# Exponentials with a bias from PSUM in the second attention block of a two-layer fused kernel

### What does this kernel compute?

```python
def step(carry, kv):
    o, m, l = carry
    kj, vj = kv
    s = jnp.einsum('bhnqd,bhkd->bhnqk', qb, kj) * scale
    m_new = jnp.maximum(m, s.max(axis=-1))
    p = jnp.exp(s - m_new[..., None])
    alpha = jnp.exp(m - m_new)
    l_new = alpha * l + p.sum(axis=-1)
    o_new = (alpha[..., None] * o + jnp.einsum('bhnqk,bhkd->bhnqd', p, vj)) / l_new[..., None]
    return ((o_new, m_new, l_new), None)
(o, _, _), _ = jax.lax.scan(step, (o0, m0, l0), (kb, vb))
```

### Which lines change?

In block 1, VectorE no longer subtracts. ScalarE takes each group's exponential straight from PSUM, with minus the row's maximum over all 256 keys as its bias, four instructions of 128x256 in place of one of 128x1024. The factors `al` become exp(running maximum of the block minus row maximum), and the running sum is a plain scan, held at 2^-120 or above. The exponential of the factors goes behind the four others. TensorE's scores of a pair wait for the first two exponentials of the pair before (`g_eh`) and no longer for a subtraction (`g_d`).

```diff
--- before.py
+++ after.py
@@ -43,6 +43,7 @@
 NSCALE, NFLOOR, NBIAS = float(2.0 ** 24), float(2.0 ** -62), float(12 * np.log(2.0))
 MASKED = -1.0e30
 BIG = float(np.finfo(np.float32).max)
+TINY = float(2.0 ** -120)
 
 
 C_G, C_B, C_B2, C_B1A, C_B1G, C_QS, C_QSR, C_KS, C_KSR, NV = 0, 1, 2, 3, 6, 9, 10, 11, 12, 13
@@ -122,6 +123,7 @@
         mx = sb("mx", [P, 2, 16])
         bm = sb("bm", [P, 2, 16])
         LIM = sb("LIM", [P, 16])
+        RUN = sb("RUN", [P, 16])
         sm = sb("sm", [P, 2, 16])
         rq = sb("rq", [P, 4, 4])
         nb = sb("nb", [P, 2, 4])
@@ -234,6 +236,8 @@
         g_w = sem("g_w")
         g_f = sem("g_f")
         g_dl = sem("g_dl")
+        g_nb = sem("g_nb")
+        g_eh = sem("g_eh")
         g_cp = sem("g_cp")
         g_pn = sem("g_pn")
         g_tp = sem("g_tp")
@@ -402,7 +406,7 @@
         OPS, BEHIND = 14, 8
         WEIGHTS_FROM, WEIGHTS_PER_STEP = 4, 2
         WEIGHTS_ABS, WEIGHTS_SIGN = (1, 7), (6, 13)
-        ZEROED = 7
+        ZEROED = 9
 
         def steps(e, base, stages, beside=None):
 
@@ -1000,7 +1004,10 @@
                     e.wait_ge(s_pz, ZEROED)
                 e.wait_ge(g_qev, FIRST + n + 1)
 
-                e.wait_ge(g_d, FIRST + 2 * n - k)
+                if k == 0:
+                    e.wait_ge(g_d, FIRST + 2 * n)
+                elif t:
+                    e.wait_ge(g_eh, t)
                 for j in range(2):
                     for h in range(2):
                         r = slice(h * DH, (h + 1) * DH)
@@ -1090,7 +1097,7 @@
             def exps(t, n):
 
                 p = t % 2
-                e.wait_ge(g_d if k else g_mx, FIRST + (2 * n + 2 if k else n + 1))
+                e.wait_ge(g_nb if k else g_mx, n - PAIRS + 1 if k else FIRST + n + 1)
                 e.wait_ge(g_pn, FIRST + n - 1)
                 e.wait_ge(g_w, FIRST + n - 1)
                 if k == 0:
@@ -1101,10 +1108,14 @@
                     i.then_inc(g_exp, 1)
                 else:
                     a, d = (v[:, p, :].rearrange("p (g k) -> p g k", k=4)[:, :, 1:4] for v in (al, dl))
+                    for g in range(4):
+                        h, j = divmod(g, 2)
+                        i = e.activation(pe_[:, p, g * S:(g + 1) * S], PS[:, score_bank(k, n, h), j * S:(j + 1) * S],
+                                     ACT.Exp, bias=nb[:, p, g:g + 1], scale=DH ** -0.5)
+                        if g == 1:
+                            i.then_inc(g_eh, 1)
                     e.wait_ge(g_dl, n - PAIRS + 1)
-                    e.activation(a, d, ACT.Exp, scale=DH ** -0.5)
-                    e.activation(pe_[:, p, :], s1[:, p, :], ACT.Exp,
-                                 scale=DH ** -0.5).then_inc(g_exp, 1)
+                    e.activation(a, d, ACT.Exp, scale=DH ** -0.5).then_inc(g_exp, 1)
 
             def evac_pt(t, n):
 
@@ -1135,7 +1146,7 @@
 
         def block_dve(e, k):
 
-            SOFT, WGHT = (2, 1), (0, 2)
+            SOFT, WGHT = (2, 1), (0, 3)
             before = k * NS
 
             def soft(t, n):
@@ -1167,12 +1178,8 @@
                     chain(i)
                     e.tensor_tensor_scan(mx[:, p, :], LIM[:, :], bm[:, p, :], 0.0, ALU.min, ALU.max).then_inc(g_mx, 1)
                     e.wait_ge(g_mx, FIRST + n + 1)
-                    for j in range(2):
-                        e.tensor_tensor(
-                            s1[:, p, j * 512:(j + 1) * 512].rearrange("p (g q) -> p g q", g=8),
-                            PS[:, score_bank(k, n, j), :].rearrange("p (g q) -> p g q", g=8),
-                            mx[:, p, 8 * j:8 * j + 8].rearrange("p (g o) -> p g o", o=1)
-                            .broadcast_to([P, 8, 64]), ALU.subtract).then_inc(g_d, 1)
+
+                    e.tensor_scalar(nb[:, p, :], mx[:, p, 3:16:4], -(DH ** -0.5), None, ALU.mult).then_inc(g_nb, 1)
                 assert chain.n == SOFT[k]
 
             def weights(t, n):
@@ -1187,7 +1194,9 @@
                 chain = Chain(e, s_cw, (n - before) * WGHT[k])
                 chain(e.tensor_reduce(sm[:, p, :], pe_[:, p, :].rearrange("p (g q) -> p g q", g=16),
                                       AX.X, ALU.add))
-                chain(e.tensor_tensor_scan(ls[:, p, :], al[:, p, :], sm[:, p, :], 0.0, ALU.mult, ALU.add))
+                chain(e.tensor_tensor_scan(ls[:, p, :], RUN[:, :], sm[:, p, :], 0.0, ALU.mult, ALU.add))
+
+                chain(e.tensor_scalar(ls[:, p, :], ls[:, p, :], TINY, None, ALU.max))
                 e.reciprocal(wt[:, p, :], ls[:, p, :]).then_inc(g_w, 1)
                 assert chain.n == WGHT[k], chain.n
 
@@ -1261,7 +1270,7 @@
                 e.wait_ge(g_mx, FIRST + n + 1)
                 m = mx[:, p, :].rearrange("p (g k) -> p g k", k=4)
                 e.tensor_tensor(dl[:, p, :].rearrange("p (g k) -> p g k", k=4)[:, :, 1:4],
-                                m[:, :, 0:3], m[:, :, 1:4], ALU.subtract).then_inc(g_dl, 1)
+                                m[:, :, 0:3], m[:, :, 3:4].broadcast_to([P, 4, 3]), ALU.subtract).then_inc(g_dl, 1)
 
             def signs(s):
                 if s in WEIGHTS_SIGN:
@@ -1557,6 +1566,8 @@
             chain(e.memset(al[:, :, :], 0.0))
             chain(e.memset(LIM[:, :], BIG))
             chain(e.memset(LIM[:, 0:16:4], -BIG))
+            chain(e.memset(RUN[:, :], 1.0))
+            chain(e.memset(RUN[:, 0:16:4], 0.0))
             chain(e.memset(WG[QCH[2][1]:P, 2, :, :], 0.0))
             assert chain.n == ZEROED
             e.wait_ge(s_co, 16 * 3)
```

### What does the profiler show before the change?

One profiled execution on the slowest core, in us unless ns is written; L12 is line 12 of the kernel. 1 busy time (PEld: TensorE's weight loads), 2 busy tenths in 40 slices (PEclk: granted clock), 3 DMA queues, 4 the chain that ended last, 5 costly groups with the idle time before them and its releaser, 6 DMA issues.

```text
span 436.9 us, 18398 instructions; the slowest of 8 cores (427.6 to 436.9 us)
## 1 busy us (share of the span) xinstructions
PE 389.4 (89%) x7636; PEld 313.8 (72%) x7636; DVE 308.5 (71%) x839; ACT 304.7 (70%) x927; POOL 216.3 (50%) x241
## 2 busy tenths in 40 slices
PE   6859888789998999999979999999998886798886
PEld 5646567577877787878867878787877775665675
DVE  2749988566766576767657676768686685998396
ACT  2549841768987898889877979797979563566340
POOL 1063341866665757485728484846474100575010
PEclk8889999999998999999989999999999999899999
DMA  6992006000034002400231006100000000000000
GB/s 155 321 320 106 1 1 193 5 2 4 3 95 152 3 4 72 175 3 5 67 139 43 4 3 210 37 3 3 6 3 3 4 1 0 2 0 1 3 1 12
DMA packets 10478, 23.70 MB, mean 54 GB/s; under 512 B 1086, under 2 KB 8476, under 8 KB 9628
## 3 DMA queue, kind: packets, MB, share of 16 engines
q1 hardware_dynamic: 10396, 22.54, 16.2%
HBM read 22.40 MB, written 0.13 MB: 52 GB/s over the span
## 4 chain that ended last, share of the span: by engine, by line
PE 61%; DVE 17%; issue 8%; ACT 6%; DMA 2%; SPq 2%; POOL 2%; DVEq 0%; ACTq 0%; POOLq 0%
PE PS L460 12%; PE PS L511 6%; PE PS L482 5%; PE PS L537 5%; PE PS L550 4%; PE PS L492 4%; PE PS L1023 3%; PE PS L1034 3%; PE PS L497 3%; PE PS L1007 2%; PE PS L575 2%; DMA MSK<-in_mask 2%; PE PS L597 2%; DVE lk L790 2%; DVE bm L1164 2%
## 5 line engine op out<-in xcount | busy, mean ns | idle before, releaser
L680 ACT ACTIVATE SH<-PS,nb,rq 128x64 f32<-128x64 f32 x192 | 75.2, 405 | 17.0 <-DVE nb L803 16.8
L920 POOL TENSOR_TENSOR rt<-rt,LT 128x512 f32<-128x512 f32 x48 | 61.8, 1287 | 47.1 <-DVE rt L767 47.1
L929 POOL TENSOR_TENSOR qk<-t,rt 128x512 f32<-128x512 f32 x48 | 61.3, 1277 | 2.1 <-DVE t L777 0.4
L460 PE MATMUL PS<-XS,WL 128*128 128x128 f32 x384 | 57.1, 294 | 1.8 <-DVE XS L865 1.1
L937 POOL TENSOR_TENSOR SH<-SH,rs 128x256 f32<-128x256 f32 x48 | 29.5, 616 | 57.6 <-DVE rs L812 57.6
L460 PEld LDWEIGHTS PS<-XS,WL 128*128 128x128 f32 x384 | 48.1, 197 | 4.6 <-DVE XS L865 1.6
L646 ACT ACTIVATE sq<-PS 128x512 f32<-128x512 f32 x48 | 28.4, 593 | 19.8 <-DVE rt L767 19.6
L680 ACT ACTIVATION_READ_ACCUMULATOR SH<-PS,nb,rq 128x1 f32 x192 | 39.2, 204 | 0.0
L537 PE MATMUL PS<-lpt,lv 32*64 32x64 f32 (+1 forms) x1728 | 35.4, 220 | 4.1 <-issue 1.9
L537 PEld LDWEIGHTS PS<-lpt,lv 32*64 32x64 f32 x1728 | 30.1, 133 | 9.6 <-DVE lpt L820 2.3
L777 DVE TENSOR_TENSOR t<-PS,LT 128x512 f32<-128x512 f32 x48 | 33.0, 688 | 5.3 <-ACT sq L646 5.0
(11 more groups left out here) (192 smaller groups left out, 904.3 us busy)
## 6 DMA issues: line engine op xcount, KB each, us to landing
WL<-in_wl SPq DMA_DIRECT2D x6, 2048.0 KB, 9.3
WB<-in_w SPq DMA_DIRECT2D x8, 512.0 KB, 8.1
W<-in_f SPq DMA_DIRECT2D x6, 341.0 KB
WM<-in_wmod SPq DMA_DIRECT2D x2, 384.0 KB, 7.8
W<-in_f SPq DMA_DIRECT2D x6, 128.0 KB
TAB<-in_tabs SPq DMA_DIRECT2D x1, 512.0 KB, 7.8
WG<-in_wgu SPq DMA_DIRECT2D x2, 128.0 KB, 5.8
W<-in_f SPq DMA_DIRECT2D x6, 42.5 KB
```

The source lines that it names most:

```text
L460: m = e.matmul(PS[:, n % 2, i * HALF:(i + 1) * HALF], WL[:, l % 2, w:w + P], x, start=True, stop=True)
L680: x = e.activation(pe_[:, p, u * DH:(u + 1) * DH], PS[:, B_ITEM[n % 2], u * DH:(u + 1) * DH], ACT.Exp, bias=nb[:, p, u:u + 1], scale=rq[:, ...
L920: e.tensor_tensor(x, x, table, ALU.mult).then_inc(s_t2, 1)
L929: e.tensor_tensor(qk[:, p, :], t1[:, p, :], rt[:, p, :], ALU.add).then_inc(s_add, 1)
```

### What were the times without the change?

| | |
|---|---|
| median of 3 runs | 443.29 us (442.62 to 475.28) |
| profiled execution, its own time | 439.57 us |
| its span, slowest core | 436.9 us (cores 427.6 to 436.9) |
| busy: PE, DVE, ACT, POOL | 389.4, 308.5, 304.7, 216.3 us |
| block 1 within the span | about 362 to 410 us |

### What was predicted before the run?

VectorE (4.33 us a pair) and nearly as long TensorE were taken to bind block 1, then ScalarE's order. Steps +7.2, first pairs +0.5, tail -0.7, clock +0.5: +7.5 us on 443.3 gives 450.8 us, between 447.0 and 454.5 us.

### Faster or slower?

Run time went up by 2.4%.

The changed kernel took 453.5 us (median of 4 runs, 449.71 to 454.34) against 442.96 us before; the ratio is 1.0245, 95% interval 1.0157 to 1.0332. Taken a second time, with the experiments, it took 455.13 us against 442.39 us, ratio 1.033 (1.0258 to 1.0402). The ratios leave out the slow executions, such as the 475.28 us of the kernel before. The change is slower by 2.4 to 3.3%; the first interval alone does not settle whether it is over 2%, the second does.

The account below looks back on a forecast made before the run.

Parts of the forecast that it names:

- Main cause: Block 1, steps 4 to 7: scores wait for two exponentials behind ScalarE's evictions, starting at about 390.0 instead of 388.27.
- The size of the wait: Steps 4 to 7 of block 1: each goes from 4.33 to about 6.05 us; 4 x 1.8 = +7.2 us.
- The first three steps: First three pairs, without evictions: loop of scores, maxima, bias, two exponentials costs 0.4 us more twice, 0.3 less once: +0.5 us.
- The tail: Tail of block 1: VectorE is no longer behind, put at -0.7 us.
- The clock: TensorE idling 2 us in 6 may be granted less clock in part of the block: +0.5 us.
- The verdict given the largest chance: Whole kernel: time within 2% of the kernel before, chance 0.65.
- The rival: Exponentials slip in without holding scores; VectorE's shorter round takes seven steps from 4.33 to 4.0 us: 441 us; no separate chance.

### Why was the prediction right about the mechanism and too small in the clock?

**Main cause, forecast and shown.** The change lets a pair's scores on TensorE wait for two exponentials of the pair before. ScalarE works in order, and from the fifth step of block 1 on it first has to evict the transposed weights, which wait for TensorE's last work of the step. So TensorE waits for work that waited for TensorE: of the 2.0 us, 1.0 us is the two evictions and 1.0 us the two exponentials behind them, with the handover. It is the largest part of the loss: +6.0 us of the 10.5 us at the full clock, and the clock falls in these waits on top of it. The prediction read this from the order lists and put the wait at about 2 us; the trace has 2.0 us ahead of the scores of pairs 5 to 7 on every core and 2.0 to 2.4 us ahead of pair 4, where pairs 5 to 7 had 0 to 0.38 us before. With only this order and this wait put into the kernel before, its subtractions and factors kept, it took 454.3 us; the changed kernel took 453.5 and 455.1 us, the kernel before 442.4 to 443.0 us. That these totals agree is in part coincidence, since this kernel loses more in the first three steps (15.9 us against 13.2 us at the full clock) and less in the last three. With the exponentials put ahead of the evictions in the changed kernel it took 448.1 us.

**The size of the wait.** Forecast: +7.2 us for four steps, as if each grew by 1.8 us (its own step times, 6.05 and 4.33 us, give 1.72 us and so 6.9 us). At the full clock, and with the stretched scan told below taken out, the steps are about 4.9, 6.04, 6.04 and 6.47 us, together 23.4 us against 17.4 us: +6.0 us. The first of the four was over-sized; it has less TensorE work ahead of the wait.

**The first three steps.** Forecast: +0.5 us. Without the stretched scan they take 3.97, 3.94 and 3.95 us against 11.5 us together: +0.3 us. What was missed is the scan of the maxima, which stretches from 0.19 to 1.49 us beside GpSimd's multiplication: 5.23 us in place of 3.95 us for the third step, and about 0.4 us in the fourth, +1.7 us in all. It does not settle the change: with the multiplication cut to a quarter, which leaves out work of six pairs, the changed kernel still took 452.9 us.

**The tail.** Forecast: -0.7 us, since VectorE would no longer be behind. Measured: 18.15 us against 18.03 us, +0.1 us. That VectorE would no longer hold the tail gave nothing; which engine sets its pace was not tested.

**The clock: the step that failed by its size.** Forecast: +0.5 us, for a TensorE that idles 2 us in 6. The four items above give +8.1 us, about 55 us for block 1; the cores of the first profile took 58.3 to 61.0 us. So the clock costs 3 to 6 us there. The kernel before lost some time to it too (46.9 us on six cores, 48.8 and 50.6 us on two), so what counts against the forecast is what is left of the measured loss: 10.5 - 8.1 = 2.4 us, and 12.7 - 8.1 = 4.6 us in the repetition. These two are estimates; they also hold whatever else differs on the slowest core, such as the 27.9 us behind block 1 in place of 26.2 us in the first profile. With idle matmuls in the same waits, 28 ahead of the scores of pairs 4 to 7 and 20 ahead of three earlier ones, the kernel took 448.8 us against 455.1 us for the change on the same chip, and block 1 54.6 us; about 0.5 us of this gain is not the clock, as most steps are 0.1 us shorter than the change's at the full clock. The prediction treated the clock as a risk, though the trace before already had a core step of 6.14 us whose scores took 2.07 us. The slowest core is not always the one that the clock hits hardest: in the repetition block 1 was longest, 63.1 us, on a core with a span of 445.3 us, and the slowest core, 452.9 us, had 60.5 us.

**The sum.** Forecast +7.5 us and 450.8 us, between 447.0 and 454.5 us, most likely within 2%. Measured +10.5 us (453.5 us), and +12.7 us in the repetition (455.1 us, above the range). That the first time lies in the range is in part luck: the wait was put 1.2 us too high, the scan's 1.7 us and the 0.8 us of the tail were missing, and these errors partly cancel, so that the sum without the clock came out only 1.1 us short. The direction and the cause held. The verdict given the largest chance, within 2%, did not hold in the repetition (1.0258 to 1.0402) and was left open by the first measurement (1.0157 to 1.0332). The rival, in which VectorE's shorter round of work counts and the time is 441 us, did not come about even with both holds gone: with the exponentials first and GpSimd's multiplication cut to a quarter, the kernel took 442.5 us, ratio 1.0017 (0.9984 to 1.0051). So even then the subtractions' removal gains nothing that can be measured: at the full clock block 1 is 47.2 us against 46.9 us.

### What carries over to other kernels?

When a change moves a release from one engine to another, look at what stands ahead of the new releaser in that engine's order: here two evictions stand there that wait for TensorE's last work, and with them in front the exponentials add their time to the step too, 1.7 us more at the full clock. Wherever an engine waits for work that itself waits for this engine's last instruction, the step becomes a sum instead of a maximum. A new wait of 2 us in 6 on TensorE should be priced twice, once as time and once as clock: here 6 us, and another 3 to 6 us by core (2.4 to 4.6 us above what the clock already cost the kernel before).

### What was not expected of the hardware?

**A small scan held by GpSimd.** The 128x16 scan on VectorE reads two tiles of SBUF (LIM and bm) and took 0.19 us alone. When it started 0.46 us into a GpSimd multiplication of 1.90 us it took 1.49 us and ended 0.05 us after the multiplication. Even the kernel before has it on core 0:

```profile
370.18 1.90 POOL L1256 TENSOR_TENSOR SH<-SH,wt 128x1024 f32<-128x1024 f32 x1
370.29 1.84 DVE L1168 TENSOR_TENSOR_SCAN mx<-LIM,bm 128x16 f32<-128x16 f32 x1
```

There too it ended 0.05 us after the multiplication. The subtraction, which reads PSUM and one small tile of SBUF, kept its 1.29 us for two beside such a multiplication (core 2 before):

```profile
387.28 1.90 POOL L1256 TENSOR_TENSOR SH<-SH,wt 128x1024 f32<-128x1024 f32 x1
387.44 1.29 DVE L1171 TENSOR_TENSOR SH<-PS,mx 128x512 f32<-128x512 f32 x2
```

The Trainium skill, "SBUF — State Buffer", section "Who interferes with whom", says that a VectorE instruction with two inputs in SBUF contends with GpSimd's reads and that the later one blocks until the earlier ends. The traces agree: each stretched scan shown here started behind the multiplication and ended 0.05 us after it. With the multiplication cut from 1.90 to 0.61 us it was over before the next scan started (384.08 against 384.32 us), and the scans went back to 0.19 us.

**A clock that falls in waits of 2 us.** On core 2 of the changed kernel TensorE sat idle ahead of the scores of block 1 for 2.0 us mostly and 3.24 us at most, and yet the granted clock was 0.75 and 0.85 in two stretches, and a step of 6.04 us became 7.60 us. On core 0 the scores of pair 2 took 2.08 us behind waits of 1.97 and 1.46 us. The kernel before has it in small, behind three waits of 1.62, 1.59 and 2.33 us on core 2: the scores that follow took 1.61 us in place of 1.13 us. Idle matmuls in the waits brought the scores back to 1.13 us in all but one pair on two cores. The Trainium skill, "TensorE: Matmul & The Clock Gate", section "What's actually happening", has the lower clock as the default that activity lifts; the run with idle matmuls agrees.
